# A two-layer graph kernel: transposes of 64 rows at a time, four layer norms on ScalarE, and new orders

## The chip, the cores and the metric

The kernel runs on the 8 cores of one Trainium2 chip, each with its own four graphs and no traffic between them. A time is in device microseconds (us) and is that of the slowest core. The two dies hold cores 0 to 3 and 4 to 7. TensorE multiplies matrices, VectorE (DVE in the profile), ScalarE (ACT) and GpSimd (POOL) work element by element, SyncE (SP) issues the transfers. Every engine runs its own list of instructions in order and waits on semaphores for the others.

## The reference

For 32 graphs of 256 nodes with 256 features and one adjacency matrix, everything in float32:

```
h = relu(layernorm(x))                              # no scale, no shift
q, k, v = h Wq' + bq, h Wk' + bk, h Wv' + bv        # 8 heads of 32
p = softmax(q k' / sqrt(32), masked where adj == 0)
x = x + concat(p v) Wo' + bo
h = relu(layernorm(x))
x = x + deg * (h Wi' + b) + adj (h Wj')             # deg: row sums of adj
```

## The kernel before

Each core holds a graph as two tiles of 128 nodes by 256 features. A float32 factor of a product is split into a rounded part and the rest (HI and LO, of the type float32r), and each product is made of three passes. The products need the features, not the nodes, on the partitions, so the normalised input, the reciprocals of the softmax's sums, and the normalised hidden rows are transposed on TensorE; so are the probabilities.

Graph n passes through these steps; a step names its functions in the code.

- Layer norm 1: `gather_1` and `moments_1` (VectorE) take the mean and variance, `scale_1` (GpSimd) makes the inverse deviation, `norm_1` (VectorE or GpSimd) subtracts and multiplies. `turn_input` (TensorE) transposes, `input_hi` (ScalarE, with the relu) and `input_lo` (VectorE) read the result out of PSUM into HT.
- `project_q`, `project_k`, `project_v` (TensorE), read out by `copy_q`, `copy_k`, `copy_v`. `scores` in two halves of four heads. `row_minima` (VectorE) adds the mask and takes each row's minimum of the negated scores, for each head; `exps` (ScalarE) makes the exponentials and their sums.
- `turn_probs` transposes two heads' exponentials into a pair of PSUM banks, `copy_probs` (VectorE or ScalarE) brings 1,024 columns to SBUF. `weigh` multiplies with v. `reciprocals`, `spread_reciprocals`, `turn_denominators` and `copy_denominators` bring the inverse sums into the same layout, `normalise` multiplies, `attended_hi` and `attended_lo` split into OT.
- `project_out`, `add_input` (X1), `gather_2`, `moments_2`, `scale_2`, `norm_2`, `turn_hidden`, `hidden_hi` and `hidden_lo` (GT), `second_layer` (512 columns wide, both weights), `neighbours_hi` and `neighbours_lo`, `add_own`, `aggregate`, `add_aggregate`, then the store.

Graph 0 enters and graph 3 leaves in halves of one tile (`t` = 0, 1); all other steps take both tiles at once. Buffers are doubled over graphs, and the eight PSUM banks are handed out by number in the calls.

The order of the work is written out by hand, one list of calls for each engine, from line 274 (GpSimd), 373 (ScalarE), 645 (VectorE) and 916 (TensorE). An argument `freed` names semaphores that say when the bank's last reader is done. Graphs are interleaved: graph 1's projections stand among graph 0's attention, and so on. `keep_busy` multiplies zeros while TensorE would wait for the first input.

`turn` (line 799) transposes one block of 128 rows by 128 columns an instruction into one bank. `turn_probs` (line 845) transposes 64 rows an instruction (64*128 in the rows): the lower and the upper half of the rows go to the two banks of a pair.

## Time and profile before

| | |
|---|---|
| median of 3 runs | 96.27 us (96.05 to 97.25) |
| profiled execution, whole | 95.11 us |
| its span, slowest core (core 2) | 93.2 us |
| spans of the cores | 91.2 to 93.2 us |
| TensorE busy (matmuls) | 82.7 us, 89% |
| VectorE busy | 76.6 us, 82% |
| ScalarE busy | 60.5 us, 65% |
| GpSimd busy | 38.0 us, 41% |

The span goes from the first to the last instruction of the core. Busy time is the sum of the engine's instructions, overlaps not counted twice; ends of matmuls are modelled. A row of a timeline has the start from the span's beginning, the duration, the engine, the line of the code, the operation, the written and read tensors and their shapes, and how many instructions were merged; what stands in brackets is the idle time before it and what ended that. Two instructions that follow each other on one engine overlap by some 0.08 us in these rows, so the cost of one in a full queue is the distance between starts.

### The profile page before, as it was taken

Reading aid. Unit: us, or ns where it says so; the run is one execution under the profiler, and the core shown is the slowest. Engines: PE = TensorE matmul, PEld = TensorE weight load, DVE = VectorE, ACT = ScalarE, POOL = GpSimd, SP = SyncE. Lnnn points to the kernel's source line nnn. Section 1 sums busy time; section 2 is a strip of 40 time slices with the busy share of each in tenths; the row PEclk is TensorE's granted clock in tenths of the full one; section 3 lists DMA queues with packets and bytes.
Section 4 is the critical chain, followed back from the end, with each engine's and each line's share of the span. In section 5 each row is a group of like instructions: output and inputs, shape, how many; then the busy total and the mean of one; then the engine's idle time right before and its main releaser. Section 6 shows DMA issues by size and latency. Waiting matters only on the chain.

```text
span 93.2 us, 2429 instructions; the slowest of 8 cores (91.2 to 93.2 us)
## 1 busy us (share of the span) xinstructions
PE 82.7 (89%) x864; PEld 67.4 (72%) x864; DVE 76.6 (82%) x241; ACT 60.5 (65%) x176; POOL 38.0 (41%) x48
## 2 busy tenths in 40 slices
PE   5996791998999799799779999999999999999960
PEld 5994770697987669579479787559976688868850
DVE  0147949899999988899699897879996999799890
ACT  5023466799799695999995967998996270214300
POOL 1075069503189992000801308855158940650000
PEclk9999999759999999999999999999999999999998
DMA  1959996000000000000000000000000000030026
GB/s 14 262 102 295 258 349 264 4 11 0 0 4 0 7 0 0 7 0 0 0 0 0 11 0 0 7 0 0 0 0 11 0 0 0 4 112 7 37 79 225
DMA packets 2749, 4.82 MB, mean 52 GB/s; under 512 B 432, under 2 KB 816, under 8 KB 2736
## 3 DMA queue, kind: packets, MB, share of 16 engines
q1 hardware_dynamic: 2736, 4.66, 17.1%
q8 instruction: 7, 0.11, 0.5%
q14 instruction: 6, 0.05, 0.2%
HBM read 3.61 MB, written 1.05 MB: 50 GB/s over the span
## 4 chain that ended last, share of the span: by engine, by line
PE 60%; DVE 24%; issue 8%; ACT 3%; POOL 1%; DVEq 0%; ACTq 0%; POOLq 0%
PE banks L795 10%; PE banks L787 9%; PE banks L841 9%; PE banks L867 7%; PE banks L781 7%; PE banks L899 6%; PE banks L855 6%; DVE PR L548 5%; PE banks L803 4%; DVE XN L488 3%; DVE HT L509 3%; DVE MJ L626 2%; ACT HT L320 2%; DVE OT L591 1%; PE banks L912 1%
## 5 line engine op out<-in xcount | busy, mean ns | idle before, releaser
L343 ACT ACTIVATE PR<-PR,MN 128x256 f32<-128x256 f32 x64 | 31.6, 498 | 2.0 <-DVE MN L548 2.0
L548 DVE CUSTOM_DVE_ANT_0 PR<-banks,mask 128x256 f32<-128x256 f32 x64 | 23.0, 418 | 3.3 <-PE banks L841 3.2
L343 ACT ACTIVATION_READ_ACCUMULATOR PR<-PR,MN 128x1 f32 x64 | 12.1, 190 | 0.0
L899 PE MATMUL banks<-split_ji,GT 128*128 128x512 f32 x48 | 11.8, 397 | 0.0
L351 ACT ACTIVATE PT<-banks 128x1024 f32<-128x1024 f32 x9 | 9.1, 1024 | 2.9 <-PE banks L855 2.7
L855 PEld LDWEIGHTS banks<-idn,PR 64*128 64x128 f32 x256 | 9.0, 139 | 2.5 <-issue 1.7
L209 POOL TENSOR_SCALAR ve<-mv 128x2 f32<-128x2 f32 (+1 forms) x10 | 2.3, 227 | 20.9 <-DVE mv L483 20.9
L855 PE MATMUL banks<-idn,PR 64*128 64x64 f32 x256 | 10.7, 227 | 0.1
L841 PE MATMUL banks<-K,Q 32*128 32x256 f32 x128 | 9.6, 414 | 1.2 <-DVE V L538 0.6
L899 PEld LDWEIGHTS banks<-split_ji,GT 128*128 128x128 f32 x48 | 8.8, 188 | 2.0
L557 DVE COPY PT<-banks 128x1024 f32<-128x1024 f32 x7 | 8.5, 1221 | 1.3 <-PE banks L855 1.3
L477 DVE BATCH_NORM_STATS2 bn<-X 128x6 f32<-128x256 f32 x16 | 6.2, 418 | 3.4 <-DMA X<-in_x 3.2
L867 PE MATMUL banks<-PT,V 128*32 128x256 f32 x128 | 8.4, 384 | 0.0
L795 PEld LDWEIGHTS banks<-split_v,HT 128*128 128x128 f32 x48 | 7.0, 222 | 1.5 <-issue 1.4
L787 PE MATMUL banks<-HT,split_k 128*128 128x256 f32 x48 | 6.9, 289 | 1.3 <-DVE HT L509 1.3
L841 PEld LDWEIGHTS banks<-K,Q 32*128 32x128 f32 x128 | 6.0, 187 | 2.7 <-issue 2.2
L488 DVE TENSOR_SCALAR XN<-X,mv,rs 128x256 f32<-128x256 f32 x10 | 6.7, 696 | 1.6 <-POOL rs L211 1.6
L224 POOL TENSOR_SCALAR XN<-X,mv,rs 128x256 f32<-128x256 f32 x6 | 7.6, 1268 | 0.7 <-POOL rs L211 0.7
L271 POOL TENSOR_TENSOR X<-X,deg_bias 128x512 f32<-128x512 f32 x4 | 5.2, 1289 | 6.6 <-DVE X L600 6.6
L795 PE MATMUL banks<-split_v,HT 128*128 128x256 f32 x48 | 7.8, 320 | 0.0
L781 PE MATMUL banks<-zeros 128*128 128x128 f32 x32 | 6.8, 407 | 1.0 <-DVE zeros L645 1.0
L787 PEld LDWEIGHTS banks<-HT,split_k 128*128 128x128 f32 x48 | 6.0, 188 | 2.1 <-issue 1.6
(62 smaller groups left out, 143.4 us busy)
## 6 DMA issues: line engine op xcount, KB each, us to landing
X<-in_x SPq DMA_DIRECT2D x4, 256.0 KB, 7.1
out<-X SPq DMA_DIRECT2D x3, 256.0 KB, 2.0
raw_ji<-in_weights SPq DMA_DIRECT2D x1, 512.0 KB, 8.7
rows<-in_bias_rows SPq DMA_DIRECT2D x1, 384.0 KB, 8.2
raw_k<-in_weights SPq DMA_DIRECT2D x1, 256.0 KB, 3.5
raw_q<-in_weights SPq DMA_DIRECT2D x1, 256.0 KB, 5.9
adj_i<-in_adjacency SPq DMA_DIRECT2D x1, 256.0 KB, 6.2
raw_v<-in_weights SPq DMA_DIRECT2D x1, 256.0 KB, 6.9
```

Of the source, the lines that this page charges most:

```text
L343: done = act.activation(PR[n][:, h, t], PR[n][:, h, t], ACT.Exp, scale=-1.0, bias=MN[n][:, h, t:t + 1], accum_out=DEN[n][:, h, t:t + 1])
L351: act.activation(PT[n][:, u], banks[:, pair[0]:pair[1] + 1], ACT.Copy).then_inc(pt_ok[n][u], 1)
L488: done = dve.tensor_scalar(dst[:, i], src[:, i], mv[:, i, 0:1], rs[:, i:i + 1], ALU.subtract, ALU.mult)
L548: done = dve.tensor_tensor_reduce(out=PR[n][:, h, t], in0=by_tile(bank, None)[:, t], in1=mask[:, t], scale=-SCALE, scalar=3e38, op0=ALU.ad ...
L557: dve.tensor_copy(PT[n][:, u], banks[:, pair[0]:pair[1] + 1]).then_inc(pt_ok[n][u], 1)
L781: pe.matmul(banks[:, bank, :P], zeros[:], zeros[:], start=True, stop=True)
L787: done = pe.matmul(dst[:, N * i:N * i + N], w[:, u, k, P * k_out:P * k_out + P], src[:, v, k], start=(m == 0), stop=(m == len(products) - 1))
L795: done = pe.matmul(by_tile(bank, t)[:, i], src[:, u, k, tokens(tile)], w[:, v, k], start=(m == 0), stop=(m == len(products) - 1))
L841: done = pe.matmul(by_tile(banks_of_heads[a], None)[:, t], Q[n][rows_a, c, tokens(t)], K[n][rows_a, c], start=True, stop=True)
L855: done = pe.transpose(banks[:, pair[g], at_col:at_col + P // 2], PR[n][rows_g, h, t, tokens(k)], idn[rows_g, rows_g])
L867: done = pe.matmul(in_chunks(bank, None)[HD * a:HD * a + HD, c].rearrange("p (t g i) -> p t g i", t=TT, g=2), V[n][:, k, HD * h:HD * h + H ...
L899: done = pe.matmul(banks[:, pair[tile]], GT[n][:, u, k, tokens(tile)], split_ji[:, v, k].rearrange("p w f -> p (w f)"), start=(m == 0), st ...
```

## The change

- `turn` transposes 64 rows by 128 columns an instruction, two for each block that was one, into a pair of banks. `turned` and `in_halves` describe the new layout for the readers; `relu_lo` reads it in two instructions, one a bank, all others in one.
- `norm_1(2)`, `norm_1(3)`, `norm_2(0)`, `norm_2(1)` are ScalarE's, as scale and bias of an Identity; a new VectorE step, `shift`, makes the bias from mean and inverse deviation. `norm_2(2)` moves from GpSimd to VectorE. The norms of the split halves (graph 0 first, graph 3 second) and `norm_1(1)` stay on VectorE; GpSimd has none.
- Some readers change engine: `input_hi` of graphs 2 and 3, `neighbours_hi` of 0 and 2 and `attended_hi(0)` to VectorE, `attended_lo` of graph 3 to GpSimd, and copies of q, k, probabilities and denominators in both directions (VectorE's copies of probabilities go from 7 to 5).
- All four lists are ordered anew, and banks handed out anew. The load of graph 1's input stands before that of the adjacency.

The lists are cut to their first part, TensorE's to three stretches.

```diff
+        def turned(pair, t):
+
+            blocks = FC * len(tiles(t))
+            return banks[:, pair[0]:pair[1] + 1, :blocks * (P // 2)].rearrange("p g (k i) -> p g k i", k=blocks)
+
+        def in_halves(a, t):
+
+            if t is None:
+                return a.rearrange("p c (t g i) -> p g (c t) i", t=TT, g=2)
+            return a[:, :, tokens(t)].rearrange("p c (g i) -> p g c i", g=2)
...
+            load(X[1][:], x[1], x_loaded[1])
             load(adj_i[:], adjacency[0], adj_loaded)
-            load(X[1][:], x[1], x_loaded[1])
...
             add_out_bias(1)
             scale_1(2)
             scale_1(3)
-            norm_1(3)
+            add_out_bias(2)
             weight_lo("o")
-            add_out_bias(2)
             add_out_bias(3)
+            spread_reciprocals(0)
             second_layer_lo()
+            attended_lo(0)
             spread_reciprocals(1)
...
+            attended_lo(3, 0)
+            attended_lo(3, 1)
...
-                act.activation(HT[n][:, HI, :, tokens(t)], in_chunks(bank, t), ACT.Relu).then_inc(hthi_ok[n], 1)
+                act.activation(in_halves(HT[n][:, HI], t), turned(pair, t), ACT.Relu).then_inc(hthi_ok[n], 1)
...
+            def normed(dst, src, nb, rs, ok):
+                for t in range(TT):
+                    done = act.activation(dst[:, t], src[:, t], ACT.Identity, scale=rs[:, t:t + 1], bias=nb[:, t:t + 1])
+                done.then_inc(ok, 1)
+
+            def norm_1(n):
+                act.wait_ge(nb1_ok[n], 1)
+                if n >= 2:
+                    act.wait_ge(ht_mm, entered(n - 2))
+                normed(XN[n], X[n], nb1[n], rs1[n], xn1_ok[n])
...
+            copy_q(1, bank=2)
+            norm_1(2)
+            copy_probs(0, 1, (3, 4))
+            copy_probs(0, 0, (0, 1))
+            weight_hi("o")
+            norm_1(3)
+            copy_probs(0, 2, (2, 3))
...
+            def shift(nb, mv, rs, ok):
+
+                dve.scalar_tensor_tensor(out=nb[:], in0=mv[:, :, 0], scalar=-1.0, in1=rs[:], op0=ALU.mult, op1=ALU.mult).then_inc(ok, 1)
...
+            def relu_lo(dst, pair, t, ok):
+
+                for g in range(2):
+                    done = dve.scalar_tensor_tensor(out=in_halves(dst[:, LO], t)[:, g], in0=turned(pair, t)[:, g], scalar=0.0,
+                                                    in1=in_halves(dst[:, HI], t)[:, g].bitcast(F32), op0=ALU.max, op1=ALU.subtract)
+                done.then_inc(ok, 1)
...
             weight_lo("q")
+            gather_1(1)
+            moments_1(1)
+            mask_edges()
             degrees()
-            gather_1(1)
-            mask_edges()
-            moments_1(1)
-            row_minima(0, 0, bank=3)
             norm_1(1)
-            row_minima(0, 1, bank=6)
+            row_minima(0, 0, bank=2)
+            row_minima(0, 1, bank=3)
             row_minima(0, 2, bank=5)
+            input_lo(1, None, (6, 7))
             row_minima(0, 3, bank=4)
...
+            degree_bias()
+            copy_v(0, bank=5)
+            copy_v(1, bank=6)
+            copy_k(1, bank=7)
+            input_hi(2, None, (5, 6))
+            shift_1(3)
+            input_lo(2, None, (5, 6))
+            turned_adjacency()
+            row_minima(1, 0, bank=4)
...
+            def turn(pair, src, t, mm):
+
                 stand_alone(pe, pe_passed)
                 for c in range(FC):
                     for i, tile in enumerate(tiles(t)):
-                        done = pe.transpose(in_chunks(bank, t)[:, c, P * i:P * i + P], src[:, tile, P * c:P * c + P], idn[:])
+                        for g in range(2):
+                            rows_g = slice(P // 2 * g, P // 2 * g + P // 2)
+                            done = pe.transpose(turned(pair, t)[:, g, len(tiles(t)) * c + i], src[rows_g, tile, P * c:P * c + P],
+                                                idn[rows_g, rows_g])
                 done.then_inc(mm, 1)
...
+            keep_busy(15, bank=0)
+            turn_input(0, 0, (0, 1))
+            keep_busy(1, bank=2)
+            turn_input(0, 1, (2, 3))
+            keep_busy(3, bank=5)
+            project_k(0, 0, bank=5)
+            project_q(0, 0, bank=4)
+            project_q(0, 1, bank=1)
+            scores(0, 0, (2, 3, 5, 4))
+            project_k(0, 1, bank=0)
+            turn_input(1, None, (6, 7))
+            scores(0, 1, (1, 2, 0, 3), freed=((min_ok, 2),))
+            project_v(0, bank=5, freed=((min_ok, 3),))
+            project_v(1, bank=6)
+            project_q(1, bank=2, freed=((min_ok, 6),))
+            turn_probs(0, 0, (0, 1), freed=((min_ok, 7),))
+            turn_probs(0, 1, (3, 4), freed=((min_ok, 8),))
+            project_k(1, bank=7)
+            turn_input(2, None, (5, 6), freed=((v_ok, 2),))
+            turn_probs(0, 2, (2, 3), freed=((pt_ok[0][1], 1),))
+            scores(1, 0, (4, 7, 0, 1), freed=((pt_ok[0][0], 1),))
...
+            project_k(3, bank=5, freed=((min_ok, 21),))
+            turn_probs(1, 0, (0, 1), freed=((q_ok[3], 1),))
+            turn_probs(1, 1, (6, 7), freed=((min_ok, 24),))
+            turn_probs(1, 2, (2, 3), freed=((x1_ok, 1),))
+            turn_probs(1, 3, (0, 1), freed=((pt_ok[1][0], 1),))
+            turn_probs(2, 0, (6, 7), freed=((pt_ok[1][1], 1),))
+            turn_probs(2, 1, (2, 3), freed=((pt_ok[1][2], 1),))
+            weigh(1, 0, bank=5, freed=((k_ok[3], 1),))
+            scores(3, 0, (6, 7, 2, 3), freed=((pt_ok[2][1], 1), (pt_ok[2][0], 1),))
+            turn_probs(2, 2, (0, 1), freed=((pt_ok[1][3], 1),))
+            weigh(1, 1, bank=5)
+            turn_probs(2, 3, (6, 7), freed=((min_ok, 26),))
+            weigh(2, 0, bank=2, freed=((min_ok, 27),))
+            turn_denominators(1, (0, 1), freed=((pt_ok[2][2], 1),))
+            turn_denominators(2, (6, 7), freed=((pt_ok[2][3], 1),))
+            turn_hidden(0, None, (3, 4), freed=((min_ok, 28),))
+            weigh(2, 1, bank=2)
+            scores(3, 1, (0, 1, 6, 7), freed=((r_ok[2], 1), (r_ok[1], 1),))
+            second_layer(0, pair=(4, 5))
+            project_out(1, bank=3)
+            project_out(2, bank=7, freed=((min_ok, 32),))
+            turn_probs(3, 0, (2, 3), freed=((x1_ok, 2),))
...
+            weigh(3, 1, bank=6)
+            aggregate(0, bank=1)
+            turn_hidden(1, None, (2, 3))
+            turn_hidden(2, None, (6, 7))
+            project_out(3, 0, bank=0)
+            project_out(3, 1, bank=4, freed=((mib_ok, 1),))
+            second_layer(1, pair=(2, 3))
+            second_layer(2, pair=(4, 5))
+            turn_hidden(3, 0, (0, 1))
+            turn_hidden(3, 1, (2, 3), freed=((mib_ok, 2),))
+            aggregate(1, bank=6)
```

## Rows read from the trace of the kernel before

**Rows 1.** The view of cores: span and mean granted TensorE clock.

```profile
core 2: 93.2 us, clock 0.978
```

**Rows 2.** Part 1 of the page: busy us, share of the span, instructions.

```profile
PE 82.7 (89%) x864; PEld 67.4 (72%) x864; DVE 76.6 (82%) x241; ACT 60.5 (65%) x176; POOL 38.0 (41%) x48
```

**Rows 3.** Part 4 of the page: the chain of waits by engine.

```profile
PE 60%; DVE 24%; issue 8%; ACT 3%; POOL 1%; DVEq 0%; ACTq 0%; POOLq 0%
```

**Rows 4.** TensorE's timeline, middle and end: start, duration, line, matmuls merged.

```profile
56.54 1.21 PE L855 MATMUL banks<-idn,PR 64*128 64x64 f32 x32
57.68 0.66 PE L803 MATMUL banks<-idn,RDX 128*128 128x128 f32 x4
58.26 1.07 PE L867 MATMUL banks<-PT,V 128*32 128x256 f32 x16
59.37 1.15 PE L841 MATMUL banks<-K,Q 32*128 32x256 f32 x16
60.45 1.93 PE L867 MATMUL banks<-PT,V 128*32 128x256 f32 x32
...
65.14 0.71 PE L855 MATMUL banks<-idn,PR 64*128 64x64 f32 x16
65.78 1.67 PE L795 MATMUL banks<-split_o,OT 128*128 128x256 f32 x12
67.29 2.96 PE L899 MATMUL banks<-split_ji,GT 128*128 128x512 f32 x12
...
77.57 5.77 PE L899 MATMUL banks<-split_ji,GT 128*128 128x512 f32 x24
```

**Rows 5.** TensorE's timeline, 16 to 24 us, core 2.

```profile
16.28 0.63 PE L803 MATMUL banks<-idn,XN 128*128 128x128 f32 x4 [2.05 <-DVE XN L488]
...
18.33 2.79 PE L795 MATMUL banks<-split_v,HT 128*128 128x256 f32 x12
...
22.07 1.70 PE L787 MATMUL banks<-HT,split_k 128*128 128x256 f32 x12 [0.31 <-DVE HT L509]
```

**Rows 6.** TensorE's timeline of core 4, clock 1.000, the same call.

```profile
21.46 1.70 PE L787 MATMUL banks<-HT,split_k 128*128 128x256 f32 x12 [1.42 <-DVE HT L509]
```

**Rows 7.** VectorE's timeline, core 2.

```profile
11.01 0.74 DVE L477 BATCH_NORM_STATS2 bn<-X 128x6 f32<-128x256 f32 x2
...
13.54 0.42 DVE L548 CUSTOM_DVE_ANT_0 PR<-banks,mask 128x256 f32<-128x256 f32 x1 [1.30 <-PE banks L841]
...
14.23 1.91 DVE L488 TENSOR_SCALAR XN<-X,mv,rs 128x256 f32<-128x256 f32 x2
...
29.00 1.77 DVE L472 TENSOR_SCALAR deg_bias<-rows,deg 128x256 f32<-128x256 f32 x2
30.69 0.41 DVE L548 CUSTOM_DVE_ANT_0 PR<-banks,mask 128x256 f32<-128x256 f32 x1
...
31.04 0.41 DVE L548 CUSTOM_DVE_ANT_0 PR<-banks,mask 128x256 f32<-128x256 f32 x1
...
36.92 0.69 DVE L509 SCALAR_TENSOR_TENSOR HT<-banks,HT 128x512 fp32r<-128x512 f32 x1 [0.31 <-ACT HT L320]
...
46.38 2.35 DVE L557 COPY PT<-banks 128x1024 f32<-128x1024 f32 x2
...
72.58 0.80 DVE L488 TENSOR_SCALAR XN<-X,mv,rs 128x256 f32<-128x256 f32 x2
...
89.38 1.34 DVE L643 TENSOR_TENSOR X<-banks,X 128x512 f32<-128x512 f32 x3
```

**Rows 8.** Groups by line: count, busy us, mean ns, idle before and its releaser.

```profile
L343 ACT ACTIVATE PR<-PR,MN 128x256 f32<-128x256 f32 x64 | 31.6, 498 | 2.0 <-DVE MN L548 2.0
...
L224 POOL TENSOR_SCALAR XN<-X,mv,rs 128x256 f32<-128x256 f32 x6 | 7.6, 1268 | 0.7 <-POOL rs L211 0.7
```

**Rows 9.** ScalarE's timeline: the two halves of `attended_hi(3)`.

```profile
74.56 0.75 ACT L361 ACTIVATE OT<-OF 128x256 fp32r<-128x256 f32 x2 [0.95 <-DVE OF L581]
```

**Rows 10.** Busy time by stretch: length, each engine, granted clock, DMA.

```profile
18.00:19.00 1.00, 1.00 (x7) 0.67 (x4) 0.59 (x5) 1.00 (x4) 0.00 (x0) 0.50 0.00 0
```

More of the change, by code:

```diff
@@ L414, in _ @@
             exps(2, 3)
+            copy_probs(1, 1, (6, 7))
+            copy_k(3, bank=5)
             exps(2, 4)
-            copy_probs(1, 3, (4, 5))
-            copy_q(3, bank=1)
+            copy_probs(2, 1, (2, 3))
             exps(2, 5)
@@ L420, in _ @@
             exps(2, 7)
-            copy_probs(2, 1, (4, 5))
-            copy_probs(2, 2, (2, 3))
-            copy_denominators(2, bank=6)
+            copy_probs(2, 2, (0, 1))
+            copy_probs(2, 3, (6, 7))
+            norm_2(0)
+            copy_denominators(2, (6, 7))
             exps(3, 0)
@@ new lines, in _ @@
+            input_lo(3, None, (4, 5))
+            normalise(0, bank=3)
+            copy_v(2, bank=6)
+            attended_hi(0)
+            row_minima(2, 0, bank=7)
+            row_minima(2, 1, bank=2)
+            row_minima(2, 2, bank=0)
+            row_minima(2, 3, bank=1)
+            row_minima(2, 4, bank=5)
+            row_minima(2, 5, bank=3)
+            reciprocals(1)
+            row_minima(2, 6, bank=6)
+            copy_q(3, bank=1)
+            row_minima(2, 7, bank=7)
+            add_input(0, bank=2)
@@ new lines, in _ @@
+            copy_probs(1, 0, (0, 1))
+            copy_probs(1, 2, (2, 3))
+            gather_2(0)
+            copy_probs(2, 0, (6, 7))
+            moments_2(0)
+            copy_probs(1, 3, (0, 1))
+            row_minima(3, 0, bank=6)
+            row_minima(3, 1, bank=7)
+            row_minima(3, 2, bank=2)
+            reciprocals(2)
+            shift_2(0)
+            spread_reciprocals(2)
+            copy_v(3, bank=4)
+            row_minima(3, 3, bank=3)
+            copy_denominators(1, (0, 1))
@@ L733, in _ @@
[L733 removed]
+            add_input(2, bank=7)
             reciprocals(3)
             spread_reciprocals(3)
[L736 to L745 removed]
+            copy_probs(3, 1, (0, 1))
@@ L746, in _ @@
+            moments_2(1)
+            gather_2(2)
+            copy_denominators(3, (0, 1))
+            shift_2(1)
+            moments_2(2)
+            neighbours_lo(0, pair=(4, 5))
+            normalise(3, 0, bank=6)
+            normalise(3, 1, bank=6)
+            norm_2(2)
+            add_own(0, pair=(4, 5))
+            hidden_lo(1, None, (2, 3))
+            add_input(3, 0, bank=0)
             gather_2(3, 0)
+            add_input(3, 1, bank=4)
             moments_2(3, 0)
-            add_input(3, 1, bank=4)
@@ L810, in turn_input @@
                 await_readers(freed)
-                turn(bank, XN[n], t, ht_mm)
+                turn(pair, XN[n], t, ht_mm)
             def project_q(n, c=None, bank=0, freed=()):
@@ new lines, in _ @@
+            turn_probs(0, 3, (0, 1), freed=((min_ok, 12),))
+            project_k(2, bank=2, freed=((q_ok[2], 1),))
+            turn_input(3, None, (4, 5), freed=((min_ok, 14),))
+            turn_denominators(0, (0, 1), freed=((pt_ok[0][3], 1),))
+            weigh(0, 0, bank=3, freed=((min_ok, 15),))
+            weigh(0, 1, bank=3)
+            scores(2, 0, (7, 2, 0, 1), freed=((r_ok[0], 1), (min_ok, 16),))
+            project_v(3, bank=4)
+            scores(2, 1, (5, 3, 6, 7), freed=((min_ok, 17),))
@@ L988, in _ @@
+            second_layer(3, 0, pair=(0, 0))
             second_layer(3, 1, pair=(7, 7))
-            aggregate(2, bank=6)
-            aggregate(3, 0, bank=0)
+            aggregate(2, bank=2)
+            aggregate(3, 0, bank=1)
             aggregate(3, 1, bank=3)
```

351 lines of the change are left out of this document (115 added, 236 removed).

## The prediction, made before the changed kernel was run

> **What bounds it now.** I read the views from the coarse to the fine. The view of cores comes first: the profiled core takes 93.2 us [rows 1], its run 95.11, so 1.9 us lie around the span and I leave them alone. The 95.11 stand 1.16 below the median of 96.27; I work in the profiled execution and carry the difference over to the median. Part 1 of the page shows two engines that are nearly full, TensorE 89% and VectorE 82% [rows 2], and the chain of waits gives 60% of the span to the first and 24% to the second [rows 3]. So the question of each stage is which of the two ends it.
>
> TensorE's timeline shows what a kind of group costs. A `turn` of four 128-row transposes takes 0.58 us from its start to the next group's (57.68 to 58.26). A `turn_probs` of sixteen 64-row ones takes 0.64 (65.14 to 65.78), two in a row 1.14 (56.54 to 57.68), so the second costs 0.50: 31 ns each, and 0.14 for leaving the kind. `weigh` shows the same, 1.07 alone and 1.93 for two: 0.86 and 0.21, of which 0.07 are the modelled end. A projection takes 1.51 where the second layer, of its own kind, follows it [rows 4].
>
> The early timeline holds the one long stall. The input transposes of graph 1 wait 2.05 us for VectorE's `norm_1(1)`, and `project_k(1)` starts only at 22.07, behind `input_lo(1)` [rows 5]; on a core that kept its full clock it waits 1.42 us too [rows 6], so the clock is not the cause. VectorE's rows tell why: that norm took 1.91 us, where `norm_2(1)`, two like instructions, took 0.80. From the first row minimum, 13.54, VectorE then needs 17.15 us to reach the first one of graph 1, at 30.69 [rows 7].
>
> **The change, stage by stage.** First the prices. A `turn` becomes eight 64-row transposes of exactly the form of `turn_probs`: 8 x 31 ns = 0.25 us, and 0.14 if another kind follows, so 0.25 to 0.39 for 0.58 [rows 4]. There are the equivalent of twelve, and without the change of kind each saves 0.44 - 0.25 = 0.19: 2.3 us. Counted in the lists, the changes of kind go from 57 to 42; 15 at 0.09 to 0.14 are 1.4 to 2.1. TensorE thus loses about 4 us of work, and gets three more calls of `keep_busy`, which lie in the wait for `input_lo(0, 1)`: nothing, unless they outlast it.
>
> A norm on ScalarE is shown by no row. From below the nearest is `attended_hi`, two of 128x256 in 0.75, so 0.37 each; from above the exponential, also with a bias per row, 0.50 [rows 8, 9]. I take 0.45, between them, 0.9 a norm, 3.6 for four. VectorE gives up `norm_1(2)`, GpSimd three norms at 1.27 an instruction [rows 8], 7.6 us, of which VectorE takes `norm_2(2)` in place of `norm_2(1)`. The Trainium skill (ScalarE: Activation LUTs, What ACT_TABLE_LOAD costs) puts such an instruction with two per-row operands at about 0.28 + 0.09 + 256 x 0.83 ns = 0.59 us, overlapping its neighbour by 0.09, which by estimate makes 4.0 us of the four; its rules for authors would leave an add and a multiply on VectorE altogether. The rows bear that rule out only while GpSimd is idle: 0.80 there, 1.91 beside GpSimd.
>
> The `shift` is new: two elements a row, between nothing and the 0.8 of a whole norm; I take 0.15, as it is small. VectorE's other instructions I price by columns: two copies of 1,024 in 2.35, so 1.18 each, 0.6 for 512 and 0.35 to 0.42 for 256; a minimum 0.345, a head 0.69 [rows 7]. `relu_lo` in two halves becomes two instructions of 256, at worst the 0.80 of a norm's pair, for one that is recorded at 0.69: 0.1 more, ten times, 1 us in all. Reading a pair of banks is nothing new, as the copies of 1,024 do it; reading them in runs of 64 I count at nothing, for want of a row, and at worst at the 0.1 a second instruction costs. The two loads that change places are of one size; graph 1's input was there when `gather_1(1)` ran at 11.01 [rows 7], so the adjacency is there by then, and its first use now comes at some 11.4: nothing.
>
> Stage 1, to the first minimum of graph 1. `norm_1(1)` now stands before the first minimum, in VectorE's idle time, and before GpSimd's `weight_lo(v)`, whose contention made it 1.91. The scores do not move, so the first minimum stays at 13.5. From there VectorE has 8 heads at 0.69 (5.5), `input_lo(1)` and `(2)` 1.5, two gathers 1.35, two moments 0.5, two shifts 0.3, `degree_bias` 0.85, two `copy_v` 1.25, `copy_k(1)` 0.85, `input_hi(2)` and the turned adjacency 1.2: 13.3 us. Gone to ScalarE are a norm and a copy of probabilities. TensorE's sum keeps ahead: scores(0,1) at 15.0, two v, q, two `turn_probs` and k end at 23.4, half a microsecond before VectorE wants k. Graph 1 starts at 26.9 instead of 30.69: **-3.8**. If GpSimd still gets in the way of `degree_bias`, which took 1.77 for two instructions [rows 7], 0.9 of it is lost. The norms add a wait on ScalarE for VectorE's `shift`. Behind `norm_1(2)` stand the copies (0, 1) and (0, 0), for which `turn_probs(0, 2)` and `scores(1, 0)` wait: its shift comes at 21.5, ScalarE, after six heads at 0.98 and a copy, at 21.9, so it doesn't wait. `norm_1(3)` waits 0.3, with `copy_probs(0, 2)` behind it, which nothing needs before 28; `norm_2(0)` finds its shift done.
>
> Stage 2, to `scores(3, 1)`. VectorE has 20 heads (13.8), four copies of probabilities (4.7), two `copy_q` (1.7), two v, the halves of input 3, reciprocals, `add_input(0)` and the rest: 27.1 us, to 54.0. ScalarE between the first exponential of graph 2 and `copy_denominators(2)` has 16 exponentials 7.9, four copies 4.0, k, the norm and the denominators 2.2: 14.1 of some 14.6 us. Both are full, so TensorE's shorter groups win nothing here; `scores(3, 1)` wait for both engines' denominators, and with about 1.1 us of waits among eleven turns they start at 56.0 for 59.37 [rows 4]. The lead shrinks from 3.8 to 3.4: **+0.4**. But `weigh(2, ...)` and `turn_hidden(0)` are then already done.
>
> Stage 3, to `second_layer(1)`. TensorE's own sum: scores 1.1, layer 2.9 (24 matmuls in 5.77), two projections 3.1, four `turn_probs` 2.1, denominators 0.35, `weigh` 1.9, `aggregate(0)` 1.15, two turns 0.6, `project_out(3, ...)` 1.6: 14.8, and 1.2 for waits on the copies of probabilities, one of some 1.2 us for each pair of banks, as far as TensorE's own work between doesn't cover them: 16.0; from 59.37 to 77.57 it was 18.2 [rows 4]: **-2.2**. GpSimd now takes the two `attended_lo(3)`; its norms have left, so they start at once, at about what VectorE paid.
>
> Stage 4, to the last VectorE row, 90.72 [rows 7]. Two layers at 2.9, two short turns, two half layers, three aggregates: **-0.3**, for the turns alone.
>
> Together -5.9: 89.2 in the profiled execution, 90.4 on the median. I keep 0.9 back, because hand-overs between engines stand at nothing in sums of full queues: **91.3 us**.
>
> **Rivals.** First, the clock falls. In the rows the granted clock sat at 0.50, the 1.2 GHz level, at 18 to 19 us, after TensorE had idled 2.05 us [rows 5, 10], and the v projection took 2.79 for the 1.67 of another [rows 4, 5]: 1.1 us there, and I price a whole fall at 1.5; before, it was hidden behind VectorE. The stretch from `turn_probs(1, 0)` on is made of short transposes with gaps; two falls there or in stage 1 uncovered give 3.0 us: 94.2 at the worst, about 93.8 with part hidden. For it speaks that the gaps remain; against it that the longest becomes shorter than 1 us.
>
> Second, VectorE and ScalarE take the gain back: both are full in stage 2, VectorE gains 1.7 us of work over the kernel (second copies of input and neighbours, halves, shifts), and strict queues wait at each new order. If stage 3 gains nothing and stage 2 loses 1.5, it ends at 95.0, no difference to be measured (2% of the median is 1.9 us, about what runs of this kernel can tell).
>
> Third, slower. A 64-row turn takes two banks, and from `turn_probs(1, 0)` to `scores(3, 1)` eleven of them follow one another, where before three projections stood among them and TensorE could work on. Their readers are eight copies at 1.0 to 1.2, two of denominators and one relu pair: some 10.8 us. If each turn has to wait for the reader of the one before, and the exponentials for the scores behind them, these add to TensorE's 11.3 us rather than lie beside them. About two thirds of them unhidden, 7 us, make it slower than 98.2; all of them would end at 102. Against it: `turn_probs` takes pairs already, and its two in a row ran in 1.14 without a gap [rows 4]. The Trainium skill (TensorEngine Tiling (Array Packing), Gotcha 1: PSUM Pressure) states this against the change: row tiles need banks of their own, so packing by rows raises the pressure on them. No row here shows it as a stall.
>
> That the 64-row transposes would not run two at a time is excluded by the 31 ns of the same form.
>
> **Chances.** The forecast, 89.3 to 93.6, has 0.60. Better than that, with stage 2 also gaining, 0.06. The clock 0.12, the gain taken back 0.14, the banks 0.08. Faster by over 2% (below 94.3) are the first three, 0.78; same 0.14; slower 0.08. The range reaches from 88.9 (all the waits free, the norms at 0.37) to 95.5, past the second rival's 95.0.
>
> **What would show it.** Right: `turn` groups at some 0.3 us, the first minimum of graph 1 near 27, `scores(3, 1)` near 56, `second_layer(1)` near 72, full clock throughout, and no wait of TensorE for VectorE of 1 us before 25. Wrong: long waits of the copies or of TensorE between `turn_probs(1, 0)` and `scores(3, 1)`, VectorE or ScalarE waiting for the norms' shifts, or a granted clock of 0.5 in stage 2. The likeliest mistake is stage 2, where three engines come out nearly equal.

## The result, and the profile after

The changed kernel takes **90.4 us** (median of four runs, 89.96 to 93.82); the kernel before took 96.16 in the four runs beside it. The ratio is 0.942, with a 95% interval of 0.932 to 0.952. In some executions one or several cores show the lower clock for a few microseconds and the run takes up to some 4 us longer; the ratios leave such outliers out, the medians do not. For differences below 1 us I therefore also read the *length* of a core whose clock stayed up: from the start of its first `scores` to the end of its last VectorE row. It leaves out how late the first input came, which differs by over 1 us from core to core.

The page of the changed kernel, parts 1, 2 and 4 (its profiled execution took 89.96, its span is 88.2 on core 1):

```profile
PE 78.2 (89%) x918; PEld 64.7 (73%) x918; DVE 76.0 (86%) x257; ACT 61.4 (70%) x178; POOL 32.2 (37%) x44
...
PEclk9999999999999999999999999999999999999999
...
PE 61%; ACT 17%; issue 10%; DVE 9%; DVEq 0%; ACTq 0%
```

Against [rows 2, 3]: TensorE is busy 4.5 us less and GpSimd 5.8, VectorE nearly as long as before. Of the 4.5 a good part is the clock of the old core: on core 4 of the kernel before, at full clock, TensorE is busy 80.0, so 1.8 less, or 2.8 without the multiplications of zeros (5.6 us there, 6.6 here). VectorE's share of the chain fell from 24% to 9%, ScalarE's rose from 3% to 17%. There is no dip in the clock where [rows 10] had 0.50.

VectorE's timeline in the first stage (start, duration, line, tensors, instructions merged, and in brackets the idle time before):

```profile
12.69 0.73 DVE L497 TENSOR_SCALAR XN<-X,mv,rs 128x256 f32<-128x256 f32 x2 [0.35 <-POOL rs L223]
13.48 0.42 DVE L580 CUSTOM_DVE_ANT_0 PR<-banks,mask 128x256 f32<-128x256 f32 x1
...
21.12 0.16 DVE L510 SCALAR_TENSOR_TENSOR nb<-mv,rs 128x2 f32<-128x2 f32 x1
21.50 0.59 DVE L481 TENSOR_SCALAR deg_bias<-rows,deg 128x256 f32<-128x256 f32 x2
...
25.72 1.09 DVE L467 CAST adjT_r<-adjT_i 128x512 fp32r<-128x512 int32 x1
26.73 0.41 DVE L580 CUSTOM_DVE_ANT_0 PR<-banks,mask 128x256 f32<-128x256 f32 x1
```

These answer to [rows 7]. `norm_1(1)` stands ahead of the first minimum and takes 0.73 instead of 1.91; from the first minimum of graph 0 to that of graph 1 VectorE needs 13.25 us instead of 17.15. A `shift` costs 0.16, and `degree_bias` 0.59 where it cost 1.77. The cast of the turned adjacency takes 1.09, beside GpSimd's `weight_lo("o")` (25.25 to 26.53), where it took 0.62 before.

The 17.15 are those of a core whose clock had fallen. VectorE's timeline of core 4 before, at full clock, has 16.72:

```profile
13.34 0.43 DVE L548 CUSTOM_DVE_ANT_0 PR<-banks,mask 128x256 f32<-128x256 f32 x1 [1.31 <-PE banks L841]
...
30.06 0.41 DVE L548 CUSTOM_DVE_ANT_0 PR<-banks,mask 128x256 f32<-128x256 f32 x1
```

TensorE's timeline, the same core:

```profile
14.10 0.46 PE L844 MATMUL banks<-idn,XN 64*128 64x64 f32 x8
...
32.26 0.47 PE L844 MATMUL banks<-idn,XN 64*128 64x64 f32 x8
32.56 0.42 PE L844 MATMUL banks<-idn,RDX 64*128 64x64 f32 x8
32.90 1.93 PE L909 MATMUL banks<-PT,V 128*32 128x256 f32 x32
...
48.24 1.15 PE L883 MATMUL banks<-K,Q 32*128 32x256 f32 x16 [0.32 <-ACT PT L361]
...
55.48 1.15 PE L883 MATMUL banks<-K,Q 32*128 32x256 f32 x16
...
72.34 5.76 PE L941 MATMUL banks<-split_ji,GT 128*128 128x512 f32 x24
```

The wait of 2.05 us of [rows 5] is gone: graph 1's input is transposed at 14.10 at once. A `turn` takes 0.30 before its own kind and 0.34 before another (32.26, 32.56, 32.90), where [rows 4] had 0.58. `scores(3, 1)` start at 55.48 (59.37 before), `second_layer(1)` at 72.34 (77.57 before). So the lead is 4.0 us after the first stage, 3.9 after the second, 5.2 after the third.

The third stage holds the one new stall of 1 us. The timeline of core 1 over it, engines mixed:

```profile
61.78 0.75 DVE L486 BATCH_NORM_STATS2 bn<-X 128x6 f32<-128x256 f32 x2
61.83 2.67 POOL L266 TENSOR_TENSOR X<-X,deg_bias 128x512 f32<-128x512 f32 x2 [1.86 <-DVE X L627]
...
63.34 1.44 DVE L601 COPY RDX<-RD 128x512 f32<-128x512 f32 x1
...
64.70 1.21 DVE L589 COPY PT<-banks 128x1024 f32<-128x1024 f32 x1
...
66.02 0.46 PE L844 MATMUL banks<-idn,RDX 64*128 64x64 f32 x8 [1.07 <-DVE PT L589]
...
69.14 1.16 DVE L497 TENSOR_SCALAR XN<-X,mv,rs 128x256 f32<-128x256 f32 x2
69.42 1.46 POOL L259 TENSOR_TENSOR OT<-OF,OT 128x256 fp32r<-128x256 f32 x2 [0.53 <-ACT OT L371]
...
70.44 0.47 PE L844 MATMUL banks<-idn,XN 64*128 64x64 f32 x8 [0.47 <-DVE XN L497]
```

TensorE waits 1.07 us at 66.02 for `copy_probs(3, 1)`, which stands on VectorE behind `spread_reciprocals(3)`. That copy (63.34) takes 1.44 and ends 0.28 after GpSimd's two `add_deg_bias` (61.83 to 64.50); the same copy of graph 2 took 0.43 at 51.98, with GpSimd idle. At 69.14 the pair of `norm_2(2)` takes 1.16 beside GpSimd's `attended_lo(3)`, and TensorE waits 0.47 for it. ScalarE waits too, 1.46 us for VectorE's `shift_2(1)`, which stands behind the copy; the turn of that norm, at 69.51, does not wait for it.

### The profile page after: what moved, and what is told of

Its sections match the earlier page's. It is cut to its first block, busy times and chain, and to the rows that moved or that the text cites. A ratio compares the mean times of both kernels' runs of the same rounds, so it can differ in the third digit from the quotient of the medians.

```text
span 88.2 us, 2551 instructions; the slowest of 8 cores (87.4 to 88.2 us)
## 1 busy us (share of the span) xinstructions
PE 78.2 (89%) x918; PEld 64.7 (73%) x918; DVE 76.0 (86%) x257; ACT 61.4 (70%) x178; POOL 32.2 (37%) x44
## 3 DMA queue, kind: packets, MB, share of 16 engines
q1 hardware_dynamic: 2736, 4.66, 16.7%
## 4 chain that ended last, share of the span: by engine, by line
PE 61%; ACT 17%; issue 10%; DVE 9%; DVEq 0%; ACTq 0%
PE banks L941 13%; PE banks L825 10%; PE banks L833 9%; PE banks L883 9%; ACT PR L353 8%; PE banks L819 6%; PE banks L909 5%; PE banks L844 4%; ACT PT L361 3%; PE banks L897 3%; ACT XN L328 2%; ACT K L323 1%; DVE PT L589 1%; DVE XN L497 1%; DVE X L675 1%
## 5 line engine op out<-in xcount | busy, mean ns | idle before, releaser
L353 ACT ACTIVATION_READ_ACCUMULATOR PR<-PR,MN 128x1 f32 x64 | 12.8, 200 | 0.0
L361 ACT ACTIVATE PT<-banks 128x1024 f32<-128x1024 f32 x11 | 11.0, 1018 | 0.7 <-PE banks L897 0.6
L897 PE MATMUL banks<-idn,PR 64*128 64x64 f32 x256 | 10.1, 226 | 0.7 <-issue 0.5
L259 POOL TENSOR_TENSOR OT<-OF,OT 128x512 fp32r<-128x512 f32 (+1 forms) x5 | 5.3, 1077 | 10.0 <-DVE OT L619 9.5
L223 POOL TENSOR_TENSOR rs<-ve,minus_half 128x2 f32<-128x2 f32 (+1 forms) x10 | 6.6, 660 | 0.8
L819 PEld LDWEIGHTS banks<-zeros 128*128 128x128 f32 x38 | 6.0, 248 | 1.2 <-DVE zeros L677 1.0
L497 DVE TENSOR_SCALAR XN<-X,mv,rs 128x256 f32<-128x256 f32 x8 | 5.4, 699 | 1.6 <-POOL rs L223 1.6
L833 PEld LDWEIGHTS banks<-split_v,HT 128*128 128x128 f32 x48 | 5.9, 188 | 1.0 <-issue 0.7
```

Source lines behind the costliest of these rows:

```text
L223: pool.tensor_tensor(rs[:, span(t)], ve[:, span(t)], minus_half[:, span(t)], ALU.pow).then_inc(ok, 1)
L353: done = act.activation(PR[n][:, h, t], PR[n][:, h, t], ACT.Exp, scale=-1.0, bias=MN[n][:, h, t:t + 1], accum_out=DEN[n][:, h, t:t + 1])
L361: act.activation(PT[n][:, u], banks[:, pair[0]:pair[1] + 1], ACT.Copy).then_inc(pt_ok[n][u], 1)
L497: done = dve.tensor_scalar(dst[:, i], src[:, i], mv[:, i, 0:1], rs[:, i:i + 1], ALU.subtract, ALU.mult)
L819: pe.matmul(banks[:, bank, :P], zeros[:], zeros[:], start=True, stop=True)
L833: done = pe.matmul(by_tile(bank, t)[:, i], src[:, u, k, tokens(tile)], w[:, v, k], start=(m == 0), stop=(m == len(products) - 1))
```

## The experiments

The edits are shortened: calls of one list stand in one line, some arguments are left out. All lengths are of cores at full or nearly full clock, read from the same two rows: of the profiled core after, from 12.12 (first `scores`) to 85.29 (last row, 83.93 and 1.36), 73.2. They are those of most such cores; the others are named below the table.

| kernel | median us | length us | against after |
|---|---|---|---|
| before | 96.16 | 78.0 to 78.2 | +4.9 |
| after | 90.4 | 73.2 to 73.3 | |
| the same again | 92.12 | 73.2 | 0.0 |
| 128-row turns | 92.43 | 73.6 to 73.8 | +0.4 |
| old norms | 90.93 | 73.9 to 74.5 | +0.9 |
| orders alone | 91.21 | 73.6 to 73.8 | +0.5 |
| before, norm first | 94.08 | 76.6 to 76.8 | +3.5 |
| bias late | 89.42 | 72.2 | -1.0 |
| bias late, `norm_2(2)` on ScalarE | 90.30 | 72.5 to 72.6 | -0.7 |
| less keep_busy | 92.64 | 73.2 | 0.0 |
| one pair | 93.26 | 75.1 | +1.9 |
| weigh late | 92.97 | 74.3 | +1.1 |
| norm late | 94.38 | 75.3 | +2.1 |

Cores that stand apart have a wait of their own. In the two kernels with the bias late, TensorE stops inside `weigh(1, 1)` for 0.39 to 0.94 us, for nothing that the profile shows, on two cores each (73.2 and 73.5, 73.3 and 73.6); so it does on one core of norm late (76.6) and, by 0.28 to 0.57, on cores of the old norms. On one core of the orders alone (75.0) and one of weigh late (75.4) GpSimd's `weight_lo("v")` starts 0.3 us after the start of `norm_1(1)`, which then takes 1.77 and 1.75. On one core before (77.2) and one of norm late (74.3) that norm was cheap, as told below.

**The same again.** No edit.

> The changed kernel once more, on the chip on which the next three run, so that they can be held against it. Both theories expect the time of its first runs, 90.4 us, within 0.5.

Measured: 92.12, with a range of 90.03 to 93.83. The median missed the expectation; the lowest run meets it, and the length is the same to 0.1 us on all its cores. In the two longest runs cores had a mean clock of 0.972 and 0.981. Medians of this kernel thus differ by 1.7 us between two times of measuring, so small differences are read from the lengths.

**128-row turns.** `turn` and its readers as before, all else as after.

```diff
-for g in range(2):
-    done = pe.transpose(turned(pair, t)[:, g, ...], src[rows_g, tile, ...], idn[rows_g, rows_g])
+done = pe.transpose(in_chunks(pair[0], t)[:, c, P * i:P * i + P], src[:, tile, ...], idn[:])
```

> The changed kernel with the transposes of `turn` 128 rows wide again, in the first bank of each pair, and their readers in one instruction; norms and orders as changed. Theory (stages 1 and 2 end on VectorE and ScalarE, only the stages after scores(3, 1) end on TensorE): the turns that count are the denominators of graph 3, the hidden rows of graphs 1 to 3, and those of stage 2 that the scores wait for; five to seven turns at 0.2 to 0.28 us, 1.0 to 2.0 us slower than the changed kernel: 91.4 to 92.4. The first minimum of graph 1 stays at 26.7. Rival (TensorE bounds the whole): all twelve count, 2.4 to 3.4 us: 92.8 to 93.8.

Measured: 92.43, but 0.4 us on the length, below both theories. `scores(3, 1)` came 0.45 later and the end 0.4: what is lost is lost before `scores(3, 1)`, and the turns behind it, on which the theory counted, cost nothing. TensorE's timeline of it, core 1:

```profile
52.70 1.09 PE L841 MATMUL banks<-idn,RDX 128*128 128x128 f32 x8
53.86 0.63 PE L841 MATMUL banks<-idn,XN 128*128 128x128 f32 x4
54.42 1.07 PE L905 MATMUL banks<-PT,V 128*32 128x256 f32 x16
```

Each turn is dearer by 0.2 (0.56 from 53.86 to 54.42, for 0.39 with 64 rows), but the two turns of denominators end where the 64-row kernel waited 0.45 us for ScalarE's norm. That wait takes up most of the difference.

**Old norms.** The four norms back: graph 2's first and graph 1's second on VectorE, the other two on GpSimd.

```diff
-norm_1(2), norm_1(3), norm_2(0), norm_2(1)     # ScalarE
-shift_1(2), shift_1(3), shift_2(0), shift_2(1) # VectorE
+norm_1(2), norm_2(1)                           # VectorE
+norm_1(3), norm_2(0)                           # GpSimd
```

> The changed kernel with its four ScalarE norms on the engines of before: norm_1(2) and norm_2(1) on VectorE in the places of their shifts, norm_1(3) and norm_2(0) on GpSimd. Theory (the norms are worth what they take from VectorE's full queue in stage 1): the first minimum of graph 1 comes 0.5 to 1.5 us later (a norm for a shift, and GpSimd's norm beside VectorE's copies), but norm_2(0) on GpSimd no longer waits behind ScalarE's copies in stage 2, so that the end is 0 to 1.0 us later: 90.4 to 91.4. Rival (the moved norms are the main part of the gain, since GpSimd's norms block VectorE): 2 us or more: above 92.4.

Measured: 0.9 on the length, the top of the theory's range. Most of it lies in two new waits behind `scores(3, 1)`, on TensorE's timeline of core 3:

```profile
56.96 3.04 PE L954 MATMUL banks<-split_ji,GT 128*128 128x512 f32 x12 [0.42 <-DVE GT L547]
...
69.33 1.18 PE L967 MATMUL banks<-MJ,adjT_r 128*128 128x256 f32 x8 [0.58 <-DVE MJ L673]
```

`second_layer(0)` waits for `hidden_lo(0)` and `aggregate(0)` for `neighbours_lo(0)`, both VectorE's. The first of these waits stands in place of the 0.45 that the changed kernel waits for ScalarE's `norm_2(0)`; the second follows `norm_2(1)`, which takes VectorE 0.74 where the shift took 0.16. The first stage loses nothing: the first minimum of graph 1 comes 0.45 earlier than in the changed kernel, against the theory, as by the rows the cast of the turned adjacency, which now starts beside GpSimd's `norm_1(3)`, takes 0.55 instead of 1.09.

**Orders alone.** Both edits together: wide turns, old norms, new orders.

> Both undone: transposes 128 rows wide, the four norms on the engines of before, only the orders (and the readers' engines) as changed. Theory: the orders hold most of the gain, the sum of the two runs before is lost: 1.0 to 3.0 us above the changed kernel, 91.4 to 93.4, still 3 us or more below the kernel before. Rival (transposes and norms make the gain, the orders only fit them): 94.5 or more, within 2 us of the kernel before.

Measured: 91.21, just below the theory's range, ratio 0.955 (0.945 to 0.965) to before, 0.5 us on the length over after. The new orders (with the readers that changed engines) hold some 4.4 of the 4.9 us. The two edits are not additive: undone together they cost less than the norms alone. Why is open.

**Before, norm first.** In the kernel before, `norm_1(1)` ahead of the first minimum, with what it needs.

```diff
-degrees(), gather_1(1), mask_edges(), moments_1(1), row_minima(0, 0), norm_1(1)
+gather_1(1), moments_1(1), mask_edges(), degrees(), norm_1(1), row_minima(0, 0)
-load(adj_i), load(X[1])
+load(X[1]), load(adj_i)
```

> The kernel before with one step moved: gather_1(1), moments_1(1) and norm_1(1) stand ahead of the first row minimum on VectorE (the load of graph 1's input goes ahead of the adjacency for it), and scores(0, 1) wait for the first minimum's bank. All else as before. Theory (this norm, in VectorE's idle time and before GpSimd's weight_lo(v), is half of stage 1): it takes 0.8 instead of 1.91 us and leaves VectorE's chain, the first minimum of graph 1 comes at 28.5 to 29 instead of 30.69, and 1.5 to 2 us of it reach the end: 94.2 to 94.7 for a kernel before at 96.2. Rival (TensorE is full from 22 us on and takes the lead back): less than 0.7 us reaches the end, 95.5 or more.

Measured: 94.08, ratio 0.975 (0.967 to 0.982); 1.4 us less on the length, just below the theory's 1.5 to 2. The theory holds in the main, the rival falls. On its VectorE timeline (core 0):

```profile
12.65 0.73 DVE L488 TENSOR_SCALAR XN<-X,mv,rs 128x256 f32<-128x256 f32 x2 [0.36 <-POOL rs L211]
13.37 0.42 DVE L548 CUSTOM_DVE_ANT_0 PR<-banks,mask 128x256 f32<-128x256 f32 x1
...
27.05 1.76 DVE L472 TENSOR_SCALAR deg_bias<-rows,deg 128x256 f32<-128x256 f32 x2
28.73 0.41 DVE L548 CUSTOM_DVE_ANT_0 PR<-banks,mask 128x256 f32<-128x256 f32 x1
```

The norm fits into idle time and costs 0.73; the stage takes 15.4 us for the 16.7 of a core at full clock. `degree_bias` still costs 1.76: that is more of what the changed kernel gained.

**Norm late.** The other side: in the changed kernel `norm_1(1)` goes behind the first minimum.

```diff
-norm_1(1), row_minima(0, 0), row_minima(0, 1)
+row_minima(0, 0), norm_1(1), row_minima(0, 1)
```

> The changed kernel with VectorE's norm_1(1) put back between row_minima(0,0) and row_minima(0,1), as in the kernel before; nothing else. Theory: of the first stage's 4 us half came from that place (the kernel before with the norm moved to the front won 1.7 to 2.0 us), so the first minimum of graph 1 comes 1.0 to 2.0 us later and the run ends at 91.4 to 92.4. Rival: it was the contention with GpSimd's weight_lo(v) that made the norm dear, and the new order has other work to fill the wait: the first minimum at most 0.8 us later (the norm's own 0.8 on VectorE), 90.4 to 91.2.

Measured: 94.38, above the theory's range, ratio to before 0.988 (0.981 to 0.994): this one move takes most of the gain back. On core 0, at full clock, the length grew by 2.1. The rest of the loss is the clock. Busy time by stretch (length, busy us of TensorE, its weight loads, VectorE, ScalarE, GpSimd, granted clock, DMA):

```profile
core 5: us, PE busy (x) PEld busy (x) DVE busy (x) ACT busy (x) POOL busy (x), PEclk, DMA share, GB/s
...
16.00:18.00 2.00, 1.68 (x17) 1.46 (x21) 1.87 (x10) 0.96 (x3) 1.29 (x2) 0.56 0.06 24
18.00:20.00 2.00, 2.00 (x16) 1.35 (x9) 1.81 (x11) 2.00 (x11) 0.00 (x0) 0.50 0.03 8
...
core 0: us, PE busy (x) PEld busy (x) DVE busy (x) ACT busy (x) POOL busy (x), PEclk, DMA share, GB/s
...
18.00:20.00 2.00, 2.00 (x19) 2.00 (x19) 2.00 (x13) 2.00 (x9) 0.00 (x0) 1.00 0.06 12
```

TensorE's timeline of core 5, in that place:

```profile
16.32 0.69 PE L844 MATMUL banks<-idn,XN 64*128 64x64 f32 x8 [2.03 <-DVE XN L497]
```

Both cores wait the same 2.03 us for the norm, which again takes 1.88, beside `weight_lo("v")` and the first `add_out_bias`; on core 5 the clock then falls to 0.50, the 1.2 GHz level, on core 0 not. Why the one and not the other is open. Core 5's span is 93.4 us, core 0's 90.1.

Core 1 of the same run tells the place from the contention. There GpSimd, after `weight_lo("v")`, waits 0.87 us for a transfer:

```profile
12.65 0.93 DVE L497 TENSOR_SCALAR XN<-X,mv,rs 128x256 f32<-128x256 f32 x2
...
13.97 2.51 POOL L249 TENSOR_TENSOR X<-X,rows 128x512 f32<-128x512 f32 x2 [0.87 <-DMA rows<-in_bias_rows]
```

The norm takes 0.93 and TensorE waits 1.08, and the length is 74.3. So of the 2.1 us some 0.9 are the contention and 1.2 the place: the rival named half of the cause, but the new order does not fill the wait. In the kernel before, core 0 shows the same (0.95, a wait of 1.09, length 77.2).

**Bias late.** `add_deg_bias(2)` goes behind `attended_lo(3, 1)` on GpSimd, so that `spread_reciprocals(3)` runs alone.

```diff
 add_deg_bias(1)
-add_deg_bias(2)
 scale_2(1), scale_2(2), attended_lo(3, 0), attended_lo(3, 1)
+add_deg_bias(2)
```

> The changed kernel with one GpSimd call moved: add_deg_bias(2) stands behind attended_lo(3, 1) instead of behind add_deg_bias(1). In the trace of the changed kernel spread_reciprocals(3) on VectorE takes 1.44 us beside it where spread_reciprocals(2) took 0.43, and TensorE waits 1.07 us for the copy behind it. Theory (the missing 0.8 us of stage 3 is this collision): spread_reciprocals(3) takes 0.45, TensorE's wait of 1.07 before turn_denominators(3) shrinks to 0.1 to 0.3, and the end comes 0.7 to 1.0 us earlier, 89.4 to 89.7. Rival (the wait is only replaced, by the copies on ScalarE or by norm_2(2)): 0.3 us or less.

Measured: 89.42, ratio 0.929 (0.923 to 0.934), the fastest of all; 1.0 on the length. The timeline of core 6, engines mixed:

```profile
61.59 1.30 POOL L266 TENSOR_TENSOR X<-X,deg_bias 128x512 f32<-128x512 f32 x1 [1.86 <-DVE X L627]
...
63.10 0.43 DVE L601 COPY RDX<-RD 128x512 f32<-128x512 f32 x1
...
64.77 0.46 PE L844 MATMUL banks<-idn,RDX 64*128 64x64 f32 x8
```

The copy takes 0.43, and TensorE's wait of 1.07 is gone. The whole of it was on the path.

**The second collision.** On top of the last: `norm_2(2)` on ScalarE too, behind `attended_hi(3, 1)`; VectorE makes its shift instead.

> The changed kernel with add_deg_bias(2) behind attended_lo(3,1), as in the run that was the best so far (89.42 us), and norm_2(2) given to ScalarE too, behind attended_hi(3,1); VectorE makes its shift in place of the norm. Theory: what is left of the loss in the third stage is VectorE's norm_2(2), 1.16 us beside GpSimd's attended_lo(3), for which TensorE waits 0.46 us ahead of the transposes of graph 2's hidden rows; ScalarE is idle there. Then second_layer(1) comes 0.2 to 0.5 us earlier, 88.9 to 89.2 us. Rival: ScalarE's norm ends no earlier than VectorE's (1.0 us, behind norm_2(1) and attended_hi(3)) and hidden_hi(1) queues behind it: no gain or up to 0.5 us lost, 89.4 to 89.9.

Measured: 90.30, and 0.35 more on the length than with the bias late alone. By the length the rival holds. On TensorE's timeline of core 6:

```profile
69.22 0.47 PE L845 MATMUL banks<-idn,XN 64*128 64x64 f32 x8 [0.83 <-ACT XN L328]
```

The wait rose from 0.46 to 0.83, as the norm starts only when ScalarE is through with graph 3's halves.

**Less keep_busy.** The two calls around `turn_input(0, 1)` left out; they multiply zeros.

```diff
-keep_busy(1, bank=2)
 turn_input(0, 1, (2, 3))
-keep_busy(3, bank=5)
```

> The changed kernel without its four later calls of keep_busy (one between the two halves of the first input, three behind them), the first fifteen kept. Theory (they lie in a wait, and the clock does not need them): project_k(0, 0) starts at the same 9.8, the clock stays at 1.000, the time is the same within 0.4 us. Rival (they hold the clock): the granted clock falls to 0.5 somewhere before 20 us and the end comes 1 to 2 us later.

Measured: 92.64, ratio to before 0.965 (0.957 to 0.972). Cores at full clock keep their length of 73.2, but on two cores of the profiled execution the clock fell. Busy time by stretch, as above:

```profile
core 5: us, PE busy (x) PEld busy (x) DVE busy (x) ACT busy (x) POOL busy (x), PEclk, DMA share, GB/s
...
10.00:12.00 2.00, 2.00 (x11) 2.00 (x11) 1.85 (x7) 0.47 (x1) 0.47 (x2) 0.50 1.14 175
...
core 0: us, PE busy (x) PEld busy (x) DVE busy (x) ACT busy (x) POOL busy (x), PEclk, DMA share, GB/s
...
10.00:12.00 2.00, 2.00 (x20) 1.86 (x22) 1.83 (x7) 1.03 (x3) 0.65 (x2) 1.00 1.02 290
```

Core 5 gets 11 matmuls done where core 0 gets 20, and its first `scores` start at 13.43 instead of 11.75, though `project_k(0, 0)` starts only 0.2 later (9.62 and 9.44). The slowest core counts. Over all five runs 19 of 40 cores have a mean clock below 0.985; in the eight runs of the changed kernel it is 4 of 64. The theory that these calls do nothing falls; the rival, that they keep the clock up, holds.

**One pair.** `turn_probs(1, 1)` goes to the banks of `turn_probs(1, 0)` and has to wait for their copy; `turn_probs(1, 3)` then waits for the copy of (1, 1).

```diff
-turn_probs(1, 1, (6, 7), freed=((min_ok, 24),))
+turn_probs(1, 1, (0, 1), freed=((min_ok, 24), (pt_ok[1][0], 1)))
```

> The changed kernel with one pair of banks less in stage 2: turn_probs(1, 1) goes to banks 0 and 1, behind turn_probs(1, 0), and waits for the copy of it, instead of to 6 and 7; turn_probs(1, 3) waits for the copy of (1, 1) in turn. Theory (three pairs in turn are just enough, a shortage of banks would cost a copy each): TensorE waits some 1.2 us before turn_probs(1, 1) and again some 1.0 before (1, 3), ScalarE's copy of (1, 1) stands 1.2 us longer with k and the exponentials behind it, and 1.0 to 2.2 us of it reach the end: 91.4 to 92.6. Rival (the pairs are plentiful, other work covers the wait): less than 0.5 us.

Measured: 93.26, above the theory's range; 1.9 on the length, inside its 1.0 to 2.2. TensorE's timeline, core 6:

```profile
42.77 0.71 PE L897 MATMUL banks<-idn,PR 64*128 64x64 f32 x16
45.01 1.22 PE L897 MATMUL banks<-idn,PR 64*128 64x64 f32 x32 [1.52 <-DVE PT L589]
46.89 1.71 PE L897 MATMUL banks<-idn,PR 64*128 64x64 f32 x48 [0.66 <-issue]
```

One wait for a copy, 1.52, and not two; with 0.3 more at 46.89 (0.66 for the 0.37 of the changed kernel) that is the loss, and nothing takes it up again: the stretch has no slack.

**Weigh late.** `weigh(2, 0)` and `weigh(2, 1)` go behind `scores(3, 1)`, where the kernel before has them.

```diff
-weigh(2, 0), turn_denominators(1), turn_denominators(2), turn_hidden(0), weigh(2, 1), scores(3, 1)
+turn_denominators(1), turn_denominators(2), turn_hidden(0), scores(3, 1), weigh(2, 0), weigh(2, 1)
```

> The changed kernel, with weigh(2,0) and weigh(2,1) put back behind scores(3,1), where the kernel before has them; VectorE's normalise(2) moves behind row_minima(3,5) to fit. Theory: the third stage won because these two lie in a stretch where TensorE would otherwise wait for the denominators of graphs 1 and 2. Then scores(3,1) come at most 0.5 us earlier than in the changed kernel and second_layer(1) 1.0 to 1.9 us later: 91.0 to 92.3 us where the changed kernel's median was 90.4. Rival: TensorE is full there too (in its rows from scores(3,0) to scores(3,1) it waits 0.9 us in 7.2), so that the two calls only change places: scores(3,1) 1.3 to 1.9 us earlier, second_layer(1) within 0.4 us of the changed kernel, 90.2 to 90.8.

Measured: 92.97, above the theory's range by 0.7. TensorE's timeline of core 6, at full clock:

```profile
52.64 0.46 PE L844 MATMUL banks<-idn,RDX 64*128 64x64 f32 x8 [0.66 <-ACT PT L361]
53.66 0.46 PE L844 MATMUL banks<-idn,XN 64*128 64x64 f32 x8 [0.56 <-ACT XN L328]
54.26 1.15 PE L883 MATMUL banks<-K,Q 32*128 32x256 f32 x16
```

Counted from `scores(3, 0)`, `scores(3, 1)` start 0.8 us sooner and `second_layer(1)` 1.1 later: about 1.1 of the 1.9 us of weighing had lain in waits, the rest had only changed place. On six of the eight cores the clock also fell after these two waits, which makes up the rest of the loss; on core 7 the stretch from 56 to 58 us had 0.50, on core 6, with the same two waits, 1.00.

## Why the prediction was right, and where its steps were off

**Stage 1, -3.8: right, with some luck.** The first minimum of graph 1 came at 26.73 for 26.9, by the mechanism named: the norm in VectorE's idle time, no contention on it or on `degree_bias`. Three things were not foreseen. K ended at 23.50 for 23.4, but VectorE was there first and waited 0.25 for it; the cast of the turned adjacency cost 0.5 more beside GpSimd; and the other terms of the 13.3 came out some 0.8 lower, which covered both. And 0.4 of the lead is the clock of the old core, a fall that the prediction had as hidden behind VectorE: at equal clock the stage went from 16.72 to 13.25. That the norm escapes contention hangs on when GpSimd's `weight_lo("v")` starts: 0.67 us after it on this core (12.69 and 13.36), where 0.34 after it made it 1.77 on a core of the orders alone.

The two placings of the norm give its share from both sides: 1.4 us in the kernel before, 2.1 in the changed one, where nearly half is the contention. The rest of the stage no experiment took apart; by the rows 1.2 of it are `degree_bias`.

**Stage 2, +0.4: right in kind.** `scores(3, 1)` came at 55.48 for 56.0; the lead went from 4.0 to 3.9. ScalarE did not wait for the shifts of `norm_1(2)`, `norm_1(3)` and `norm_2(0)`. The waits from `turn_probs(1, 0)` on add to 1.3 us for the 1.1 reckoned (0.37, 0.32, 0.16, 0.45).

**Stage 3, -2.2: mis-sized, -1.3.** The term that failed is "1.2 for waits on the copies of probabilities": the waits came to 1.8, TensorE's own work to 15.1 for 14.8. It took the copies as free to run, and left out that VectorE's `spread_reciprocals(3)` stands ahead of one of them, and that the change brings GpSimd's `add_deg_bias(2)` forward to where the two meet. I had used that contention twice in the first stage and did not look for it in the third. It cost 1.0 us, as the kernel with the bias late shows by taking it back; there the stage is -2.3, but with 0.8 of waits for 1.2, so that two errors cancel. That `attended_lo(3)` starts at once was right: GpSimd was free and waited 0.53 for ScalarE's part. That this is free was not: by the rows it holds up `norm_2(2)`, for which TensorE waits 0.47. No run took this collision away without another wait, as the one that moved the norm lost 0.35.

**Stage 4, -0.3:** -0.2. Together the steps give -5.4 at the last VectorE row (90.72 to 85.29) for the -5.9 of the sum; 0.3 of it is lost behind that row and around the span, so that the profiled execution is 5.1 shorter (95.11 to 89.96). The 0.9 kept back is as much as the third stage lost, though it was meant for hand-overs, which that wasn't. That the median is the raw sum's 90.4 is luck: this time it stood only 0.4 above the profiled execution instead of 1.16.

**Prices.** A turn: 0.30 to 0.41 for 0.25 to 0.39. The shift 0.16 for 0.15, the two halves of `relu_lo` 0.75 for at worst 0.80. The norm on ScalarE was too cheap at 0.45:

```profile
L328 ACT ACTIVATE XN<-X,nb,rs 128x256 f32<-128x256 f32 x8 | 4.4, 593 | 1.5 <-DVE nb L510 1.5
```

That is the group of core 1 (count, busy us, mean ns, idle before): 593 ns an instruction, two in 1.09, so 0.50 from start to start, the upper bound. The Trainium skill (ScalarE: Activation LUTs, What ACT_TABLE_LOAD costs) has it at 0.59 less an overlap of 0.09; the runs agree to the hundredth. The 0.4 us in all were not wholly hidden: at 54.09 TensorE waits 0.45 for `norm_2(0)`, on the way to `scores(3, 1)`.

**What the parts are worth.** The prediction listed "about 4 us of work" less for TensorE; at equal clock, the zeros left out, 2.8 are gone. But the 64-row turns are worth 0.4 us on the path, the four norms 0.9, both together 0.5: most of the work saved on turns lies where TensorE waits for VectorE or ScalarE in any case, in the second stage as the prediction said, and in the third too. The gain is the orders', with the readers that changed engines: `norm_1(1)` 1.4 to 2.1, the weighing of graph 2 1.1, and by the rows alone `degree_bias` 1.2.

**The step that was wrong without harm** is the `keep_busy` at "nothing": left out, they cost 2.2 us on the median. The rival of the falling clock came about in part: three of the eight runs of the changed kernel have cores below 0.985, four cores in all, and took 92.8 to 93.8 us, the rival's own price; the sign "full clock throughout" holds in the profiled execution, not in all. It stayed rare because of these zeros and of the closed gaps: four experiments that opened gaps of 0.6 to 2.0 us brought it on 17 of 32 cores (one pair, weigh late), 20 of 32 (norm late) and 19 of 40 (less keep_busy), and their medians lie 2.2 to 4.0 us above 90.4, the moved work included. The rival of the banks did not come about. Its mechanism is real, at a smaller price: a single pair fewer costs 1.9 us, and that kernel is still faster than before (ratio 0.972, 0.966 to 0.979). The Trainium skill (TensorEngine Tiling (Array Packing), Gotcha 1: PSUM Pressure) warns of row tiles needing banks of their own; the banks handed out here just suffice, and the wait of 1.52 us is what it cost to have one pair less.

## What to carry to other kernels

When two engines' lists are reordered, go through every place where an elementwise instruction of VectorE now stands beside one of GpSimd, not only the places where the old trace shows the contention. One norm moved into an idle place was worth 1.4 to 2.1 us at full clock, the work taken off the busiest engine's turns 0.4, and moving the norm back also let the clock fall on most cores. Work of TensorE that is saved counts only where TensorE ends the stage; put the rest of its work into the waits of the others, and know that such fillers, zeros too, can be what holds its clock.
